# VectorE: the row quantisation of the last tile ahead of the split of the normed input, in the attention stage of a small language-model tower

## The edit

In the step of tile c of the attention stage, VectorE calls `quantise_begin(b, c - 1)` ahead of `xn_split(b, n - 1)` and no longer behind it. Nothing is added or removed; no other engine's order is touched. It acts where `nxt` and t >= 1: 15 macro tiles, three times each.

```diff
                     if t < TM - 1 and (c + 1) % TS != TS - 1:
                         decayed_k(b, c + 1)
+                    if t >= 1:
+                        quantise_begin(b, c - 1)
                     if nxt and t >= 1:
                         xn_split(b, n - 1)
-                    if t >= 1:
-                        quantise_begin(b, c - 1)
                     if t >= 2:
                         ffn_residual(b, c - 2, ffn_bank(nxt))
```

## What the kernel has to compute

```python
h = _L0_tok_ref(x, ...)                 # out = concat @ W + b; out * rsqrt(mean(out^2) + EPS) * norm_w
h = h + _L0_attn_ref(_layernorm(h))     # q, k = silu(x @ Wq), silu(x @ Wk); v = x @ Wv; decay log_sigmoid(x @ Wf)
                                        # per chunk: o = masked decayed scores @ v + decayed q @ state
                                        # o = o * rsqrt(mean(o^2) + EPS) * norm_w; return o @ Wo
h = h + _L0_ffn_ref(_layernorm(h))

# _L0_ffn_ref
alpha = jnp.maximum(jnp.mean(jnp.abs(weight)), EPS)
w_q = ste_quantize(weight, alpha, -1.0, 1.0)
beta = jnp.maximum(jnp.max(jnp.abs(x), axis=-1, keepdims=True) / 127.0, EPS)
x_q = ste_quantize(x, beta, -127.0, 127.0)
y = jnp.einsum('bsi,oi->bso', x_q, w_q)
return y * alpha * beta
```

## Baseline

| | |
|---|---|
| time, median of 3 runs | 1660.59 us (1659.94 to 1662.6) |
| profiled execution: time, span | 1663.47 us, 1661.6 us |
| PE (TensorE matmul) busy | 1542.8 us, 93% |
| DVE (VectorE) busy | 1220.6 us, 73% |
| ACT (ScalarE) busy | 885.3 us, 53% |
| POOL (GpSimd) busy | 732.5 us, 44% |
| DVE idle ahead of the split of the normed input (L1188), until ACT's high part | 75.0 us, 48 times |
| PE idle ahead of `on_transpose` (L602), until DVE's split L1188 | 14.8 us, 15 times |
| PE idle ahead of `out_proj` (mmb, L265), until DVE's split oT (L1241) | 12.6 us, 16 times |
| PE idle ahead of `k_transpose` (trb, L629), until ACT's xqT (L961) | 9.6 us, 8 times |

### Profiler output for the unedited kernel

How to read it: one execution, slowest core, us unless ns; L and a number is a source line. 1 busy time by engine, 2 the same in 40 slices (tenths; PEclk the granted TensorE clock), 3 DMA queues, 4 the chain that set the end, 5 groups by cost and what they waited for, 6 DMA issues and landing times.

```text
span 1661.6 us, 28775 instructions
## 1 busy us (share of the span) xinstructions
PE 1542.8 (93%) x10151; PEld 839.4 (51%) x10213; DVE 1220.6 (73%) x2108; ACT 885.3 (53%) x1871; POOL 732.5 (44%) x1028
## 2 busy tenths in 40 slices
PE   5889999999999999999999899999999999999985
PEld 3345555454554545455454555545555554554553
DVE  5578687686867868687786877768687786868745
ACT  3355554655545555454655545555564555555554
POOL 4417254370734617164360734517264370824423
PEclk9899999999999999999999999999999999999998
DMA  7517254361635616264361734617254370635010
GB/s 267 158 39 165 71 146 129 82 172 36 176 99 123 151 52 174 62 163 117 90 168 43 170 91 121 154 58 176 54 155 126 90 179 31 180 82 128 14 39 26
DMA packets 145228, 189.22 MB, mean 114 GB/s; under 512 B 11904, under 2 KB 104384, under 8 KB 145088
## 3 DMA queue, kind: packets, MB, share of 16 engines
q1 hardware_dynamic: 129672, 137.04, 30.1%
q0 software_dynamic: 15360, 50.34, 13.1%
q10 hardware_dynamic: 56, 0.00, 0.0%
HBM read 123.25 MB, written 64.09 MB: 113 GB/s over the span
## 4 chain that ended last, share of the span: by engine, by line
PE 46%; DVE 23%; ACT 12%; issue 9%; DMA 8%; POOL 1%; SPq 1%; DVEq 0%; POOLq 0%; ACTq 0%
DMA catq<-cat_scr 5%; DVE catB L1158 5%; PE mma L265 4%; PE mma L267 4%; PE mma L266 4%; PE mmc L265 4%; PE mmc L267 4%; PE mmc L266 4%; DVE catT L1163 3%; DMA cat_scr<-cat 2%; PE sco L265 2%; DVE qk L1201 2%; PE sco L267 2%; PE sco L266 2%; PE mmb L265 2%
## 5 line engine op out<-in xcount | busy, mean ns | idle before, releaser
L465 POOL TENSOR_SCALAR_AFFINE_SELECT dec<-dec 128x512 f32<-128x512 f32 x64 | 44.1, 689 | 507.8 <-ACT dec L986 507.8
L1158 DVE STREAM_TRANSPOSE catB<-catq 128x512 f32<-128x512 f32 x180 | 198.5, 1103 | 10.1 <-DMA catq<-cat_scr 10.1
L1163 DVE SCALAR_TENSOR_TENSOR catT<-catB,catT 128x512 f16<-128x512 f32 x180 | 170.3, 946 | 28.9 <-ACT catT L937 28.9
L937 ACT ACTIVATE catT<-catB 128x512 f16<-128x512 f32 x180 | 111.9, 622 | 89.3 <-DVE catB L1158 89.3
L265 PE MATMUL mma<-wt,catT 128*128 128x512 f16 x384 | 147.0, 383 | 2.3 <-DVE catT L1154 2.1
L265 PE MATMUL mmc<-wt,catT 128*128 128x512 f16 x384 | 146.2, 381 | 2.1 <-DVE catT L1154 2.1
L267 PE MATMUL mma<-wt,catT 128*128 128x512 f16 x384 | 147.0, 383 | 0.0
L266 PE MATMUL mma<-wt,catT 128*128 128x512 f16 x384 | 146.8, 382 | 0.0
L267 PE MATMUL mmc<-wt,catT 128*128 128x512 f16 x384 | 146.3, 381 | 0.0
L266 PE MATMUL mmc<-wt,catT 128*128 128x512 f16 x384 | 146.1, 381 | 0.0
L420 POOL DMA_INDIRECT cat<-n_L_tok_ngram_table_dram,idx_now x128 | 123.9, 968 | 35.4 <-issue 33.0
(11 more groups left out here) (346 smaller groups left out, 4693.6 us busy)
## 6 DMA issues: line engine op xcount, KB each, us to landing
cat_scr<-cat SPq DMA_DIRECT2D x60, 768.0 KB, 3.5
catq<-cat_scr SPq DMA_DIRECT2D x240, 192.0 KB, 5.5
cumb<-cum_scr SPq DMA_DIRECT2D x64, 256.0 KB, 3.8
out_dram<-obuf SPq DMA_DIRECT2D x64, 256.0 KB, 2.3
k32T<-in_L_tok_W_dram SPq DMA_DIRECT2D x8, 256.0 KB, 6.6
cat<-n_L_tok_ngram_table_dram,idx_now POOLq DMA_INDIRECT x128, 6.4
vs<-in_L_tok_W_dram SPq DMA_DIRECT2D x4, 256.0 KB, 8.3
cat<-L_tok_unigram_table_dram,idx_now POOLq DMA_INDIRECT x64, 5.4
```

What stands on the lines that cost most here:

```text
L465: pool.affine_select(out=dec[:, :, :], in_=dec[:, :, :], compare_op=ALU.is_ge, fill=0.0, base=0, pattern=[[0, H], [1, P]], channel_multipl ...
L937: copy(catT[:, g, 0, :], catB_slot(c, g), ACT.Copy, scale=SW).then_inc(cat_hi[g], 1)
L1158: V.transpose(catB_slot(c, g).rearrange("p (q m i) -> p m q i", q=KD, m=4), catq[:, c % 2, :, g, :].rearrange("p m (j q) -> p m q j", q=KD ...
L1163: V.scalar_tensor_tensor(catT[:, g, 1, :], catB_slot(c, g), SW, catT[:, g, 0, :], ALU.mult, ALU.subtract).then_inc(cat_lo[g], 1)
```

## Forecast, written ahead of the run

The prediction had TensorE and VectorE taking turns in setting the attention stage's pace. It summed -4 us from 7 second stages and -3 us from 8 first stages to -7 us: 1653.5 us, range 1643 to 1664.

## Timing with the edit

Slower: a run takes 3.1% more time than it did.

The changed kernel takes 1713.09 us (median of 4 runs, 1708.49 to 1718.88) against 1661.59 us for the kernel before (4 runs). The ratio is 1.031, with a 95% interval of 1.0275 to 1.0346: slower by about 51 us.

What follows compares the result with a forecast made beforehand.

Steps and rivals of the forecast that it cites:

- its idle time ahead of the split: At the end of an attention step, VectorE stands idle for 1.19 us until ScalarE's high part is there.
- the length of the moved work: At ends of attention steps, the quantisation on VectorE takes 2.03 us (840.50 to 842.53), also when started in idle time.
- the prediction's reckoning: Quantisation started at 838.71 ends at 840.74, so VectorE's split begins 0.84 us later than 839.90.
- The prediction's worst case: VectorE's lead is lost, TensorE's 0.8 us slip stays in 15 stages: +12 us, 1672.5 us; over 0.2% slower has 0.17.
- TensorE's later wait for xqT (1.24 us): In a sequence's first stage it swallows TensorE's slip; its end moves by -0.35 us, in 8 stages -3 us.
- The forecast gain: Whole kernel: -7 us, to 1653.5 us; faster by over 0.2% with chance 0.63.
- one wait of TensorE for VectorE's oT: Second stages, at 860.63: 1.29 us open, half eaten by TensorE's slip; net -0.6 us, in 7 stages -4 us.
- the slip of 0.7 us: In a sequence's second stage, TensorE's delay of about 0.7 us eats half of the open 1.29 us.
- VectorE's saving: VectorE finishes quantisation and split 0.35 us sooner, saving 1.19 and giving 0.84 back, at two ends of steps.

## Afterwards

### Why the prediction was wrong

The prediction was 1653.5 us, slightly faster than before, because VectorE would do the quantisation in its idle time ahead of the split; measured were 1713.09 us, against 1661.59 us before the change.

**The main cause.** Moved forward, the first instruction of the quantisation (the norm, a TENSOR_SCALAR from SBUF to SBUF in float32) runs into two TENSOR_TENSORs of GpSimd, and it lasts 2.77 us in place of 0.88 at the end of t = 1. The split behind it, and TensorE's transposes behind the split, come about 2.6 us later in 14 of the 15 stages (in the last, where the norm takes 1.07 us, 0.9 us later). With GpSimd's two instructions held back until the norm was written, and VectorE's new order kept, the norm took 0.54 us and the kernel 1660.77 us, a ratio of 0.9986 to the kernel before (0.9973 to 0.9998) in place of 1.031.

**The step that failed** is the length of the moved work. The prediction took 2.03 us from the place where the quantisation stood and used it for the place where it would stand. At the new place the time from the start of the norm to the start of the split is 860.54 - 856.64 = 3.90 us. The split then began 1.9 us later than the prediction's reckoning, on TensorE's path. The trace of before held the sign. GpSimd's timeline there has these rows, three at the end of t = 1 and one at the end of t = 2 of the same stage:

```profile
837.85 0.95 POOL L420 DMA_INDIRECT cat<-n_L_tok_ngram_table_dram,idx_now  x1 [0.30 <-issue]
838.82 1.17 POOL L506 TENSOR_TENSOR st<-st 128x512 f16<-128x512 f32 x1
839.94 1.16 POOL L470 TENSOR_TENSOR kd<-kd 128x512 f16<-128x512 f32 x1
...
855.94 1.18 POOL L506 TENSOR_TENSOR st<-st 128x512 f16<-128x512 f32 x1
```

The norms beside the last two started at 840.50 and 855.65 and lasted 0.89 and 1.75 us: each ended 0.28 to 0.29 us after GpSimd's instruction (841.10, 857.12). A norm with nothing of GpSimd beside it took 0.54 us. The spread of 536 to 1754 ns in one group of equal instructions was the thing to explain. In the idle time into which the quantisation was moved, GpSimd had a TENSOR_TENSOR at 838.82 and the one at 839.94 back to back. An estimate from these rows, if the norm does not get in between the two, is that a norm begun at 838.7 ends at about 841.4 and is 2.7 us long. It could have been had without a run.

The Trainium skill has the mechanism in "SBUF — State Buffer", section "SBUF: two separate sides": VectorE and GpSimd share one pair of SBUF ports under an exclusive lock, which a VectorE instruction in a 2-port mode needs. "VectorE: DVE Perf Modes", section "Mode 2×_2P — use both read ports for one tensor", puts float32 tensor_scalar from SBUF to SBUF in that mode. The trace agrees: the norm is held up while a GpSimd TENSOR_TENSOR runs, and the TENSOR_REDUCE behind it took 0.69 us wherever it was read. That a port is what holds it is the page's account; the runs show the hold, not the port. The first page also has the lock go to whoever starts first. In the last stage of the changed kernel the trace agrees:

```profile
1607.24 0.54 DVE L1256 TENSOR_SCALAR xn<-hbuf,mv,ln_r 128x512 f32<-128x512 f32 x1
...
1607.46 1.33 POOL L506 TENSOR_TENSOR st<-st 128x512 f16<-128x512 f32 x1 [0.65 <-ACT st L1061]
```

The norm was first by 0.22 us and took its 0.54 us, and GpSimd's instruction took 1.33 us in place of 1.15 to 1.18. The norm at 856.64 was ahead of its TENSOR_TENSOR by 0.19 us and still waited for it, but there GpSimd was in a gather when the norm started. So it was with all 21 norms of 2.75 us or more in the changed kernel. The gather alone does not make the length: in the kernel with the two instructions held back it ran at the same place, and the norm took 0.54 us. Whether it keeps the place for the instruction behind it is not shown.

**The second part, not foreseen: the clock.** TensorE's wait for the split at the start of t = 2, 0.75 to 1.2 us before, grew to 3.4 to 3.8 us (2.1 in the last stage). In 12 of 15 stages it was followed by matmuls at the lower clock: about 15 us more of PE busy time. With about 2 us of repeated matmuls put into each of these waits, the clock was back at 0.989 over the span (0.977 in the changed kernel) and the kernel took 1702.81 us, about 10 us less. The prediction's worst case kept a slip of 0.8 us on the path, and reached only 1672.5 us.

**The place.** The change at t = 1 alone took 1708.76 us, at t = 2 and 3 alone 1668.25 us, against 1662.12 us before the change: nearly the whole loss is made at t = 1, where TensorE already stands waiting at its transposes when the split is late. The prediction held that in the first stage of a sequence TensorE's later wait for xqT (1.24 us) swallows the slip of its transposes. It did swallow what it could, since it is gone in the changed kernel (9.6 us before), but the slip was about three times as long as reckoned (2.6 us against 0.84).

**The forecast gain.** With GpSimd held back, the mechanics were near those forecast: TensorE's wait for the split grew by 0.4 us (from 1.2 to 1.6 at the longest; 0.84 was reckoned), and the wait for xqT swallowed that, shrinking from 1.22 to 0.87 us. The gain was about 1.4 us by median, or 0.14%, where 7 were forecast. One term was wrong outright. The prediction took one wait of TensorE for VectorE's oT, 1.29 us ahead of `out_proj` at 860.63, as standing open in 7 second stages. The kernel before had 16 waits for oT. Of these, 15 stand at t = 1, and the one at 860.63 is the only one of its kind; it belongs to the one norm of 1.75 us. Counted once, with the slip of 0.7 us left in the six other stages, the prediction's own terms come to about +1 us in place of -7 (an estimate). VectorE's saving did not last either: its norms took 13.0 us less, and the low part of catT, now more often beside a TENSOR_TENSOR of GpSimd, 12.9 us more. That these differences add up to the measured time was not tried.

### What to carry to other kernels

Before an instruction is moved into an engine's idle time, lay the other engines' timelines beside that time: its duration depends on its new neighbours, and the row it was read from had others. A group of equal instructions with a wide spread (here 536 to 1754 ns) is a sign that something holds some of them up, and the ends of the long ones, against the ends of another engine's instructions, can say what. Count how often a wait occurs before multiplying one row by the number of stages.

### What the runs showed of the hardware

- A float32 TENSOR_SCALAR of 128x512, SBUF to SBUF, took 0.53 to 0.56 us alone. Held up by a 128x512 TENSOR_TENSOR of GpSimd, it ended 0.27 to 0.31 us after it. Started during the gather ahead of two such instructions, it was held for both, 2.75 to 2.78 us. Started 0.37 us into the first of the two, with no gather, it got through between them in 1.07 us (at 1576.99 in the changed kernel). GpSimd's own took 1.15 to 1.18 us, with a held norm beside it or without; behind a norm they took 1.24 to 1.33.
- GpSimd's gathers (DMA_INDIRECT; those read took 0.95 to 1.01 us) held it up in some places. In the kernel before, 7 norms that began 0.47 to 0.54 us into a gather took 0.65 to 0.72 us and ended 0.24 to 0.25 us after it, as 869.25 with 0.67 us beside a gather from 868.73. Norms that began 0.16 to 0.33 or 0.75 to 0.79 us into a gather, with no TENSOR_TENSOR of GpSimd behind it, took 0.53 to 0.56 us, as the one at 540.05.
- A SCALAR_TENSOR_TENSOR of VectorE with both inputs in SBUF (catT) took 1.16 us at 542.32 beside GpSimd's TENSOR_TENSOR, and 0.68 us at 842.53 in the kernel before.
- In 12 of 15 stages of the changed kernel TensorE's clock fell to the lower level (1.2 GHz of 2.4) behind the lengthened wait, for about 3 us where it was read closely. In three it stayed at full speed over the 8 us behind the wait (from 248, 658 and 1067 us, after 3.35 to 3.36 us of waiting), while in the last stage a wait of 2.14 us was followed by a lower mean clock (0.79 over 8 us). With the change at t = 1 alone, the wait of 2.15 us in the same place left the clock full. Behind two waits of 1.4 and 1.8 us, read in the kernel with the repeated scores, the clock was full. The length of the wait alone does not say it.
